# A new static order for the same steps of a four-layer graph network

## What was changed

`STARTS` gets new numbers throughout, and `ENGINES` gives 32 of the 800 steps to another engine; such a step can run on either ScalarE or VectorE. With the order, the buffer, the PSUM bank and the semaphore value of a tile follow by its new number, and the filler matmuls by the new gaps. No other line of the kernel changes. The core of the diff, with the last four tiles of the second graph's layer 3 (each tile's mask, slope, exponential, turn, evacuation) and the six steps that follow them (sum, copy, transpose, output with residual, inverse deviation, norm):

```diff
 STARTS = [
...
-    19295, 19456, 19658, 18207, 18538, 18662, 18747, 18841, 18270, 18600, 18727, 18815, 18902, 18656, 18792,
-    18854, 18991, 19080, 18779, 18919, 18981, 19066, 19142, 19211, 19351, 19388, 19436, 19597, 19685,
...
+    19662, 18185, 18530, 18670, 18760, 18879, 18308, 18608, 18740, 18832, 18940, 18492, 18812, 18934, 19026,
+    19102, 18554, 18873, 19006, 19096, 19172, 19240, 19380, 19417, 19466, 19628, 19716,
 ]
 ENGINES = (
...
-    "vsstvvsstvvsstvtstvgvvsstvvsstvvsstvvsstvtstvgvvsstvvsstvvsstvvsstvtstvgvvsstvvsstvvsstsvsstststvgv"
+    "vsstvvsstvvsstvtstvgvvsstvvsstvvsstvvsstvtstvgvvsstvvsstvvsstvvsstvtstvgvvsstvvsstvvsstvvsstststvgv"
...
 )
```

More of the change, by code:

```diff
@@ L371 @@
 STARTS = [
[55 rows of a table removed]
[55 rows of a table added]
 ]
 ENGINES = (
[L429 to L436, removed]
+    "gvvvvtstvtstsvtvtvtvstsvstsvstsvststtvstsvstsvstvvstststvstsvstsvstsvstvttvstsvstsvstsvstvtstvstsvst"
+    "svstvvststtvstsvstsvstvvstvtstvstsvstsvstsvststtvstvvstsvstsvstststvtstvvvgvgtststvttvvvgvvgvgsvsvtv"
+    "tstvvvgvgtstststtvvvgvvgvgsvsvvvvvttttttsttttttsttttttsttttttvttvvgvttvvgvvgtstvtstvtvsststvgvvsstst"
+    "vgvvsststvgvvsststvgvtstvtstvtstststsvsstvvsstvvsstsvsstststvgvvsstvvsstvvsstvvsstststvgvvsstsvsstvv"
+    "sstsvsstststvgvvsstvvsstvvsstsvsstvtstvgvggvtsvsvtsvsvtvtvststvststvststvststtvstvtvstvtvststvstvtst"
+    "vststvstvtvststvststtvstvtvstvtvststvstststvststvststvststvststtvststvststvststvstststvstvtvstvtvsts"
+    "tvstvttvststvststvststvstststvtstvvvgvgtstststtvvvgvvgvgsvsvtvtstvvvgvgtstststtvvvgvvgvgsvsvvvvvtttt"
+    "ttsttttttvttttttvttttttvttvvgvttvvgvvtstvtststvsstvtvgvvsststvgvvsststvgvvsststvgvtstvtstvttttsvsstv"
     "vsstvvsstvvsstvtstvgvvsstvvsstvvsstvvsstvtstvgvvsstvvsstvvsstvvsstvtstvgvvsstvvsstvvsstsvsstststvgv"
```

## The computation

```python
x = ln(x + L0(x, adj))   # transformer block: 8 heads of 16, masked softmax, MLP of 512
x = ln(x + L1(x, adj))   # relational: 4 masks (adj == r), 4 weights, bias
x = ln(x + L2(x, adj))   # graph attention, 1 head
x = ln(x + L3(x, adj))   # graph attention, 4 heads
# L2, and L3 head by head:
e = leaky_relu(s1[:, :, None] + s2[:, None, :], negative_slope=0.2)
attn = softmax(where(adj > 0, e, NEG_INF), axis=2)      # L3: adj == 1
out = attn @ Wh
```

## The kernel as it stood

| | before |
|---|---|
| timed runs, median (lowest to highest) | 205.37 us (204.28 to 206.34) |
| profiled execution, its time | 205.42 us |
| its span on the slowest core (all cores) | 203.6 us (201.8 to 203.6) |
| TensorE busy | 181.2 us (89%) |
| VectorE busy | 172.6 us (85%) |
| ScalarE busy | 156.4 us (77%) |
| GpSimd busy | 48.6 us (24%) |
| mean granted TensorE clock, by core | 0.969 to 0.988 |

### Its profile

One profiled execution on the slowest core, in us unless ns is written; L12 is line 12 of the kernel. 1 busy time (PEld: TensorE's weight loads), 2 busy tenths in 40 slices (PEclk: granted clock), 3 DMA queues, 4 the chain that ended last, 5 costly groups with the idle time before them and its releaser, 6 DMA issues.

```text
span 203.6 us, 5259 instructions; the slowest of 8 cores (201.8 to 203.6 us)
## 1 busy us (share of the span) xinstructions
PE 181.2 (89%) x1792; PEld 132.8 (65%) x1792; DVE 172.6 (85%) x535; ACT 156.4 (77%) x323; POOL 48.6 (24%) x79
## 2 busy tenths in 40 slices
PE   7988999999999999999999997999988885598750
PEld 2436576777888878556897883657876664475540
DVE  0299999899999999993769989999969899879973
ACT  2478999999999797654347951699999989999920
POOL 7900006961021221400401433400200530000131
PEclk9999999999999999999999999999999999959797
DMA  5999931998000000000000000000000000000002
GB/s 130 181 150 177 253 106 62 108 217 244 2 0 3 0 3 3 5 0 3 0 3 0 0 5 0 0 0 3 2 5 0 0 3 26 0 3 3 0 3 77
DMA packets 7002, 9.07 MB, mean 45 GB/s; under 512 B 704, under 2 KB 5952, under 8 KB 6976
## 3 DMA queue, kind: packets, MB, share of 16 engines
q1 hardware_dynamic: 4352, 5.71, 11.6%
q0 software_dynamic: 2336, 2.63, 8.7%
q10 hardware_dynamic: 288, 0.39, 0.6%
HBM read 9.52 MB, written 1.31 MB: 53 GB/s over the span
## 4 chain that ended last, share of the span: by engine, by line
PE 59%; ACT 16%; DVE 11%; issue 10%; DMA 2%; DVEq 0%; POOL 0%; ACTq 0%
PE tr_ps L856 18%; PE acc_ps L869 8%; ACT masked L1187 6%; PE work_ps L992 5%; PE work_ps L972 4%; ACT probs L1130 4%; PE work_ps L961 4%; PE scores_ps L901 4%; DVE masked L1330 3%; PE scores_ps L909 2%; PE work_ps L824 2%; DMA xT_s<-xT_in 2%; ACT probs L1125 1%; DVE stats L1373 1%; PE gat_ps L909 1%
## 5 line engine op out<-in xcount | busy, mean ns | idle before, releaser
L856 PE MATMUL tr_ps<-ident,probs 128*128 128x128 f32 x416 | 63.7, 286 | 8.9 <-ACT probs L1130 6.2
L856 PEld LDWEIGHTS tr_ps<-ident,probs 128*128 128x128 f32 x416 | 48.6, 146 | 27.4 <-ACT probs L1130 12.7
L1125 ACT ACTIVATE probs<-masked,negmax 128x512 f32<-128x512 f32 x64 | 44.6, 726 | 5.2 <-DVE negmax L1330 4.1
L1135 ACT ACTIVATE probsT<-tr_ps 128x512 f32<-128x512 f32 x66 | 38.3, 596 | 9.4 <-PE tr_ps L856 8.8
L1330 DVE CUSTOM_DVE_ANT_0 masked<-scores_ps,bias 128x512 f32<-128x512 f32 x46 | 30.6, 685 | 1.9 <-PE work_ps L901 1.2
L1130 ACT ACTIVATE probs<-masked 128x512 f32<-128x512 f32 x40 | 28.7, 719 | 1.4
L1336 DVE COPY probsT<-tr_ps 128x512 f32<-128x512 f32 x38 | 25.5, 685 | 2.6 <-PE tr_ps L856 2.3
L754 POOL TENSOR_TENSOR rstd<-mv,half_neg 128x2 f32<-128x2 f32 x16 | 11.6, 727 | 63.5 <-DVE mv L1367 63.5
L992 PE MATMUL work_ps<-wide,y_parts 128*128 128x512 bf16 x96 | 23.6, 379 | 1.6 <-DVE wide L1348 1.1
L1187 ACT ACTIVATE masked<-masked,st 128x513 f32<-128x513 f32 x32 | 22.1, 714 | 0.2 <-DVE masked L1330 0.2
L761 POOL TENSOR_TENSOR rstd<-mv,half_neg 128x1 f32<-128x1 f32 x16 | 9.8, 619 | 48.1 <-DVE mv L1375 48.1
(11 more groups left out here) (224 smaller groups left out, 332.6 us busy)
## 6 DMA issues: line engine op xcount, KB each, us to landing
stack<-parts_d SPq DMA_DIRECT2D x8, 192.0 KB, 7.2
rest_s<-rest_w_in SPq DMA_DIRECT2D x1, 901.0 KB, 9.5
parts_d<-scratch SPq DMA_DIRECT2D x6, 128.0 KB, 2.1
more_s<-more_w_in SPq DMA_DIRECT2D x1, 578.0 KB, 8.5
adj_s<-adj_in POOLq DMA_DIRECT2D x1, 512.0 KB, 9.5
adjT_s<-adjT_in POOLq DMA_DIRECT2D x1, 512.0 KB, 14.5
x_s<-x_in SPq DMA_DIRECT2D x2, 256.0 KB, 10.1
stack<-parts_d SPq DMA_DIRECT2D x4, 128.0 KB, 7.5
```

Source lines behind the costliest of these rows:

```text
L856: ins = nc.tensor.transpose(tr[t % 2][:, c * P:(c + 1) * P], probs[:, t % DEEP, c * P:(c + 1) * P], ident[:])
L1125: nc.scalar.activation(probs[:, t % DEEP, :], masked[:, t % DEEP, 0:N], ACT.Exp, bias=negmax[:, t:t + 1], scale=-1.0).then_inc(exp_done, 1)
L1135: nc.scalar.activation(probsT[:, t % TURNED_DEEP], chunks(tr[t % 2]), ACT.Copy).then_inc(evac_act, 1)
```

## Forecast, written ahead of the run

It took no engine as full and the chain of waits as passing from slope to exponential on ScalarE. Pairs at 0.2 us gave 1.2 us certain, 2.4 at most, 1.8 likely: 205.4 - 1.8 = 203.6 us, range 201.2 to 206.2.

## Measured

Faster: a run takes 1.5% less time than it did.

The changed kernel took 202.08 us (median of 4 runs, 201.56 to 203.64) against 205.65 us of the kernel before in the same runs (204.28 to 206.34): ratio 0.9848, 95% interval 0.9804 to 0.9891, so 1.5% faster, or 3.1 us.

What follows compares the result with a forecast made beforehand.

Steps and rivals of the forecast that it cites:

- The price of a pair: On ScalarE, a slope followed at once by its own exponential costs 0.2 us: 0.83 us start to start against 0.61.
- The number of pairs that count: ScalarE, 150 to 193 us: six waiting slopes certain to be on the path (1.2 us), twelve at most (2.4 us).
- twelve waiting slopes: ScalarE, 150 to 193 us: eleven direct, one with a small copy between; six on the chain, four at VectorE, two beside TensorE.
- no engine is full: Graph-attention layers, last 50 us: from 160 us ScalarE is busy 18.6 of 20 us, then 14.2 of 23.
- Nothing else is removed: Whole kernel: apart from the waiting slopes, operations, waits and buffers stay the same.
- A new order can only shuffle short waits: The earlier 150 us: few slopes, TensorE almost always busy; a change of a microsecond either way.
- The way to the other side: Near the end: longer TensorE idle spells lower the clock, slowing sum matmuls; 206.8 us; slower by over 1%: 0.23.
- missed hand-over: Near the end: one of these, added to three more sum-matmul groups at low clock, makes 206.8 us.

Runs made afterwards that it cites:

- second session: The new kernel unchanged, run again on the chip of the run that moved two evacuations to VectorE: 203.46 us, ratio 0.9894 to the kernel before.

## Afterwards

### Why the prediction was right, and what of it was wrong

The forecast was 203.6 us with 201.2 to 206.2 us, that is 1.8 us less than before, through direct pairs of slope and exponential on ScalarE. Measured: 202.08 us, 3.1 us less by the ratio of 0.9848.

**The main cause.** A direct pair is a slope (the leaky ReLU of a tile) that is followed at once on ScalarE by the exponential that reads it; ScalarE then stands still. From the first slope of layer 3, at 131 us, to the last exponential ScalarE is nearly full, and there the old order has 14 direct pairs and the new one has 1. This stretch takes 61.15 us before and 57.93 us after, 3.2 us less; the 120 us ahead of it did not get shorter. With all 14 pairs split in the old kernel, by moving ten exponentials in ScalarE's list and nothing else, the stretch fell by 2.1 us on three cores (by 1.3 to 1.8 us on the others) and the kernel took 203.72 us, ratio 0.990. With 13 pairs put back into the new kernel the stretch grew by 2.66 us and the kernel took 206.76 us; with 23 it grew by 4.70 us and the kernel took 208.45 us: 0.204 to 0.205 us for each pair. So the pairs are from two thirds (2.1 us, in the old order) to four fifths (2.66 us, in the new one) of the 3.2 us.

**The price of a pair was right.** It was read as 0.2 us from one pair of timeline lines (0.83 us from start to start against 0.61), and two runs measured 0.205 and 0.204. Half of it is overlap lost: the trace shows an instruction of 0.71 us followed after 0.61, so 0.10 us of overlap, where the next needs nothing of it. On all 8 cores of the kernel before an exponential starts 0.80 to 0.83 us after the slope it reads when that stands just ahead of it, and 0.61 us after a slope of another tile. The Trainium skill, "ScalarE: Activation LUTs", section "What ACT_TABLE_LOAD costs", says that back-to-back ACTIVATEs overlap by about 93 ns; the trace agrees with 0.10 us, and shows that a reader of the previous result has none of it. The other half is the gap between the end of the slope (169.46 + 0.74 = 170.20) and the start at 170.29. A change of function is not what costs: with the slopes in pairs the step from slope to exponential takes the same 0.61 us. The same section of the Trainium skill puts every switch to another table set at a load of about 1283 ns and a drain behind it, about 2.66 us in all. The view of ScalarE's instructions before has only one such load in the whole kernel, so none in the pairs:

```profile
L1107 ACT ACT_TABLE_LOAD x1 | 1.3, 1283 | 1.7 <-PEq L1571 1.7
```

**The number of pairs that count was wrong; this is the term that was mis-sized.** The sum took six of twelve waiting slopes as certain (1.2 us), because six lay on the chain of waits, all twelve as the most (2.4 us), and nine as likely (1.8 us). The measured gain of 3.1 us is above its most, so that the time fell into the stated range was in part luck: the range was wider than the sum. The sentence on which the count rested, that no engine is full there, was a misreading. It went by ScalarE's 14.2 of 23 us from 180 us on, but that window runs on for 10 us behind the last exponential (192.8 us on that core). From 152 to 192 us ScalarE is busy 37.7 of 40 us, and 1.0 of the 2.3 us missing are gaps inside the pairs themselves. On an engine that is that full nearly every such stand-still counted, whether or not the one chain shown ran through it: the 23 pairs put back cost 0.204 us each on average. And the count began at 150 us; three more pairs stand between 131 and 139 us, and splitting them gave 0.61 us. The twelfth of the slopes counted, with a small copy between it and its exponential, cost hardly anything: the exponential starts 0.20 us after the copy, where the step behind another copy of this size starts 0.15 us after it.

**"Nothing else is removed" was not so.** From 131 us to the last exponential the new order has two evacuations fewer on ScalarE (0.48 us each) and a large and a small copy more (0.50 and 0.15 us), 0.31 us less work; and ScalarE's waits there, without the gaps in the pairs, fall from 1.31 to 0.84 us. With 13 pairs fewer at 0.204 us this makes 2.65 + 0.31 + 0.47 = 3.4 us, by this account, where 3.2 were measured.

**"A new order can only shuffle short waits" held for 120 us, not for 150.** Up to the first slope of layer 3 both kernels take 119.7 to 120.1 us. But in the next 20 us the new order gained 1.71 us, of which the three pairs are 0.6. The remaining 1.1 us goes with two evacuations fewer and one copy more on ScalarE, with the slope and the exponential of one tile, which were moved behind this stretch and took 1.3 us back there, and with 0.38 us more of waiting. That such moves pay is not shown for them singly. Moving two evacuations of the old kernel, its pairs split, to VectorE made it slower: this stretch took 0.45 us more than with the split alone, and the kernel 205.41 us, ratio 0.9968, against 203.72 us, ratio 0.990, on another chip. ScalarE then waited 1.33 us in the stretch, where it had waited 0.14: 0.50 us for a mask and 0.34 us for transposes of rows that VectorE made behind the two moved evacuations, and 0.49 us for other transposes.

**The way to the other side did not come for the kernel as a whole, but it is there on two cores.** The forecast feared idle spells of TensorE, then a low clock, and 206.8 us; 0.6 us of this stood for a missed hand-over without a row to show it. The mean granted clock of the cores was 0.979 to 0.988 after and 0.969 to 0.988 before. But on two cores of the new kernel it is 0.53 and 0.62 in the two stretches of 2 us from 154 us (core 4; TensorE was busy 1.02 of the 2 us ahead of them and all of the time in them), ScalarE waits 0.78 us for transposes, and the part from the second graph's layer 2 to the last exponential takes 0.9 us more than on the other six. In the old kernel two cores take 1.1 us more behind the last exponential, with the clock at 0.74 and 0.50 from 190 to 194 us, where 32 sum matmuls took 1.87 us. As the slowest core gives the time, such a core costs the kernel a good part of a microsecond in either order. What the prediction did not have at all is that the new order reaches the first score product of the second graph before its operands have landed: up to 1.6 us of waiting on some cores, in a second session more than in the first. The ratio was 0.9894 there instead of 0.9848, but the two intervals overlap, and that the wait made the difference is not shown.

**What stays open.** From the first slope of layer 3 to the last exponential the old order with its pairs split takes 20.57 + 38.50 = 59.07 us and the new one 19.47 + 38.46 = 57.93, so 1.14 us of difference is left. The traces say where it is: ScalarE waits 1.91 us in the first and 0.84 us in the second, whose list is also 0.31 us shorter, less 0.2 us for its one pair. The largest waits of the first, 0.75 us for one output of TensorE and 0.7 us for transposes, both behind 152 us, are not there in the second. Which of the moves on VectorE and TensorE removed them was not isolated.

### What to carry to other kernels

On an engine that is nearly full, look at the start-to-start times between its own instructions: where one reads what the one ahead of it wrote, put an independent instruction between them, if its operands are there in time; here that was worth 0.2 us a pair and 1% of the kernel in ten moves. Count all such pairs, and not only those on the chain of waits. Don't move work off the full engine onto one that is nearly full without looking at which wait it comes ahead of.

### What the runs showed that was not expected

- An exponential that reads the slope just ahead of it starts 0.80 to 0.83 us after it, one that reads an earlier slope 0.61 us after it; over 23 pairs the difference held to 0.204 us each.
- The load of the second graph's score operands landed soon enough on all 8 cores of the kernel before (one core of the old order with split pairs waited 0.3 us), and up to 2.0 us too late in kernels of the new order. In this load the cores of one run differ by more than a microsecond, so a score product that comes as soon as the load usually lands pays on the slowest core.
- From the first slope of layer 3 to the first slope of the second graph's layer 2 seven of eight cores agree to 0.01 or 0.02 us (21.18 to 21.19 us before, 19.46 to 19.51 after); nearly all that differs between cores is in the first loads, the stack load and the stretches after 152 us.
